# First norm and best-row search of a decoder layer joined into one program, with its loads and splits placed inside self attention

### Which function is being tuned?

```python
def _layernorm(x, axis=-1, eps=1e-05):
    m = jnp.mean(x, axis=axis, keepdims=True)
    v = jnp.var(x, axis=axis, keepdims=True)
    return (x - m) / jnp.sqrt(v + eps)

# self attention ends:
    out = jnp.einsum('bhqk,bhkd->bhqd', attn, v)
    out = out.transpose(0, 2, 1, 3).reshape(B, T, D)
    return jnp.einsum('btd,ed->bte', out, Wo_w) + Wo_b

# cross attention begins:
    qp = jnp.einsum('bld,ed->ble', q, Wq)
    scores = jnp.einsum('bld,bmd->blm', qp, kv)
    idx = jnp.argmax(scores, axis=-1)
    mem = jnp.take_along_axis(kv, idx[..., None], axis=1)
    mkv = jnp.einsum('bld,ed->ble', mem, Wkv)
    mk, mv = jnp.split(mkv, 2, axis=-1)
    ...

x = _layernorm(x + _L0_attn_ref(x, ...))
x = _layernorm(x + _L0_xattn_ref(x, ctx_1024, ...))
x = _layernorm(x + _L0_ffn_ref(x, ...))
```

### What was edited?

The blocks of the first norm and of the search become one block, with PSUM banks shared between them. The weights of the first norm, the bias, x, the query and key weights and the context are loaded while self attention runs; GpSimd splits the operands at the start of unit 7 and adds the bias to x at unit 11. To make room, group 3 of self attention reuses the buffers of group 0, and its loads wait for group 0's end. In the joined block the square root on ScalarE and the reciprocal on VectorE become one power on GpSimd, the normalising moves from VectorE (`tensor_scalar`) to ScalarE (`activation` with scale and offset), the transposed output has two slots instead of four, and the last two chunks' transposes stand beside the first products of the search. The zeroing of parts of w2 at the start of the cross attention block moves from VectorE to ScalarE.

```diff
         tri_b = sb(top, "tri_b", [P, P], BF16)
         ones_b = sb(top, "ones_b", [P, P], BF16)
         below_b = sb(top, "below_b", [P, P], BF16)
 
-        consts_in = sem("consts_in")
-
+        consts_in, extras_in, extras_made = sem("consts_in"), sem("extras_in"), sem("extras_made")
+
+        search = ExitStack()
+        wo_sb = sb(search, "wo_sb", [P, KD, D])
+        bo_sb = sb(search, "bo_sb", [P, D])
+        ctx2 = [sb(search, f"ctx2_{n}", [P, KD, MP2], F32R) for n in ("first", "rest")]
+        xwq_sb = [sb(search, f"xwq_{n}", [P, KD, D], F32R) for n in ("first", "rest")]
+        wkv_sb = [sb(search, f"xwkv_{n}", [P, KD, 2 * DK], F32R) for n in ("first", "rest")]
 
         att = ExitStack()
...
@@ -440,14 +410,24 @@
                                 sp.wait_ge(shift_ready, u + 1)
                                 for b, dst in enumerate(work["shift_to"]):
                                     sp.dma_start(dst, shift[:, u % 2, b]).then_inc(shift_in[u % 2], 16)
-                                if NC <= u + 2 < len(loads):
+                                if u in (2, 3):
                                     load(u + 2)
-                                if u == len(loads) and pieces:
-                                    load_pieces(sp, pieces, raw, piece_in, split_done)
+                                if u == 5:
+                                    sp.wait_ge(probs_used, first_of[NC])
+                                    load(NC + 2)
+                                if u == 6:
+                                    for dst, there in extras:
+                                        sp.dma_start(dst, there).then_inc(extras_in, 16)
+                                if u == 7:
+                                    for n, (there, _, _) in enumerate(extra_parts):
+                                        if n >= 2:
+                                            sp.wait_ge(extras_made, 2 * (n - 1))
+                                        sp.dma_start(extra_raw(n), there).then_inc(raw_in[n % 2], 16)
                             for i in range(2):
                                 sp.wait_ge(shift_in[i], 16 * len(works))
-
-                        either(sp, program)
+                            sp.wait_ge(extras_in, 16 * len(extras))
...
+                                if st["first"] and st["unit"] in extra_work:
+                                    extra_work[st["unit"]](pool)
...
+                stack_q += [sb(stage, f"stack_q{g}", [P, NC, GH, C], BF16) for g in range(1, NG - 1)] + stack_q
+                stack_k += [sb(stage, f"stack_k{g}", [P, GH, T], BF16) for g in range(1, NG - 1)] + stack_k
...
+                extra_parts = [(kt_view(there), to[0][:], to[1][:]) for there, to in ((xwq, xwq_sb), (xwkv, wkv_sb))]
+                for k in range(KD):
+                    for a in range(0, MP2, MP2 // 3):
+                        extra_parts.append((ctxT[k * P:(k + 1) * P, a:a + MP2 // 3].rearrange("(o p) d -> p o d", o=1),
+                                            ctx2[0][:, k:k + 1, a:a + MP2 // 3], ctx2[1][:, k:k + 1, a:a + MP2 // 3]))
+                extras = [(wo_sb[:], kt_view(wo)), (bo_sb[:], bo.rearrange("(a n) -> a n", a=1).to_broadcast([P, D])),
+                          (x_sb[:], x.rearrange("(n p) d -> p n d", p=P))]
+
+                def extra_raw(n):
+                    _, first, _ = extra_parts[n]
+                    return raw[:, n % 2, 0:first.shape[1] * first.shape[2]].rearrange("p (a d) -> p a d", d=first.shape[2])
+
+                def split_extras(pool):
+                    pool.wait_ge(s_set, NC * (NG - 1))
+                    for n, (_, first, rest) in enumerate(extra_parts):
+                        pool.wait_ge(raw_in[n % 2], 16 * (n // 2 + 1))
+                        nc.gpsimd.tensor_copy(first, extra_raw(n)).then_inc(extras_made, 1)
+                        pool.wait_ge(extras_made, 2 * n + 1)
+                        nc.gpsimd.tensor_tensor(rest, extra_raw(n), first.bitcast(F32), ALU.subtract).then_inc(extras_made, 1)
+
+                def add_bias(pool):
+                    pool.wait_ge(extras_in, 16 * len(extras))
+                    pool.wait_ge(extras_made, 2 * len(extra_parts))
                     for c in range(NC):
...
+                        mine = x_sb[:, TC * c:TC * (c + 1)]
+                        nc.gpsimd.tensor_tensor(mine, mine, bo_sb[:].rearrange("p (o d) -> p o d", o=1).to_broadcast([P, TC, D]),
+                                                ALU.add).then_inc(extras_made, 1)
+
+                attention("self", stage, [(steps, works)], [stack_k[g][KS:KS + 2, :, c * C:(c + 1) * C] for g in range(NG - 1) for c in range(NC)], loads,
+                          lambda u: o_unit(*chunks[u]), extras, extra_parts, extra_raw, raw_in, {7: split_extras, 11: add_bias})
...
-        def deviation(act, c, rstd, var_ready, std_ready):
-            act.wait_ge(var_ready, c + 1)
-            nc.scalar.activation(rstd[:, TC * c:TC * (c + 1)], rstd[:, TC * c:TC * (c + 1)], ACT.Sqrt).then_inc(std_ready, 1)
-
-        def normalise(dve, link, c, x_sb, mv, rstd, std_ready, normed):
-            dve.wait_ge(std_ready, c + 1)
-            link(nc.vector.reciprocal(rstd[:, TC * c:TC * (c + 1)], rstd[:, TC * c:TC * (c + 1)]))
-            for n in range(TC * c, TC * (c + 1)):
-                nc.vector.tensor_scalar(x_sb[:, n], x_sb[:, n], mv[:, n, 0:1], rstd[:, n:n + 1],
-                                        ALU.subtract, ALU.mult).then_inc(normed, 1)
...
+                banks = psum(search, "search_banks", [P, 8, C])
+                pp, pq, pc, pa = banks[:, 0:4], banks[:, 4:6], banks[:, 6], banks[:, 7]
+                py, pt, pk, pkv = banks[:, 0:2], banks[:, 6:8], banks[:, 4:6], banks[:, 4]
...
+                        def root(c):
+                            mine = rstd[:, TC * c:TC * (c + 1)]
+                            pool.wait_ge(n1_var_ready, c + 1)
+                            nc.gpsimd.tensor_tensor(mine, mine, minus_half[:], ALU.pow).then_inc(n1_rstd_ready, 1)
...
+                        turns(0, 0)
+                        turns(0, 1)
+                        projected(0)
+                        cross_keys()
+                        turns(0, 2)
+                        projected(1)
+                        cross_values()
+                        turns(0, 3)
+                        projected(2)
+                        turns(1, 0)
+                        projected(3)
+                        turns(1, 1)
+                        u = 0
+                        for n in range(NT):
+                            for i in ahead[n]:
+                                project(i)
+                            if n == 0:
+                                turns(1, 2)
+                                pe.wait_ge(y_read, NT)
+                            if n % TC == 0:
+                                pe.wait_ge(qp_ready, KD * (n // TC + 1))
+                            for a, b in cols:
+                                if u >= 4:
+                                    pe.wait_ge(near_copied, u - 3)
+                                for k in range(KD):
+                                    mm = product(pp[:, u % 4, 0:b - a], [q[:, k, n * P:(n + 1) * P] for q in qp],
+                                                 [w[:, k, a:b] for w in ctx2], k == 0, k == KD - 1)
+                                mm.then_inc(near_ready, 1)
+                                u += 1
+                            if n == 0:
+                                turns(1, 3)
+                            if n == 2:
+                                pe.wait_ge(set2, 6)
+                                pe.wait_ge(rest_read, KD * NC)
+                                nc.tensor.matmul(pc[:, 0:MT], zeros_b[:, 0:P], zeros_b[:, 0:MT], start=True, stop=False, skip_group_check=True)
+                            if n >= 2:
+                                tally(n - 2)
...
+                        def normalise(c):
+                            act.wait_ge(n1_offset_ready, c + 1)
+                            for n in range(TC * c, TC * (c + 1)):
+                                nc.scalar.activation(x_sb[:, n], x_sb[:, n], ACT.Identity, bias=n1_offset[:, n:n + 1],
+                                                     scale=rstd[:, n:n + 1]).then_inc(n1_normed, 1)
...
+                        turned_over(0, 0)
+                        turned_over(0, 1)
+                        keys_copied()
+                        turned_over(0, 2)
+                        act.wait_ge(mk_copied, len(mk_cols))
+                        act.wait_ge(mk_split, 1)
+                        nc.scalar.copy(mk_parts[:, 0], mk[0:DK, :]).then_inc(mk_split, 1)
+                        turned_over(0, 3)
+                        normalise(0)
+                        turned_over(1, 0)
+                        normalise(1)
+                        turned_over(1, 1)
+                        normalise(2)
+                        u = 0
```

(94 more changed lines are left out.)

751 lines of the change are left out of this document (300 added, 451 removed).

### What did one profiled run look like?

One profiled execution on the slowest core, in us unless ns is written; L12 is line 12 of the kernel. 1 busy time (PEld: TensorE's weight loads), 2 busy tenths in 40 slices (PEclk: granted clock), 3 DMA queues, 4 the chain that ended last, 5 costly groups with the idle time before them and its releaser, 6 DMA issues. The chain is left out here.

```text
span 1221.4 us, 17952 instructions
## 1 busy us (share of the span) xinstructions
PE 1027.8 (84%) x6184; PEld 511.1 (42%) x6184; DVE 884.5 (72%) x1794; ACT 585.6 (48%) x805; POOL 286.7 (23%) x268
## 2 busy tenths in 40 slices
PE   7639999999999999976499957989989768889960
PEld 4312333333333333235278841332323216678860
DVE  5739999887899888207279989988878824745545
ACT  1311466666666666752344312755556542333322
POOL 6721101211021100015400026522010122332225
PEclk9866999999999999987699966999989988989995
DMA  5540379800000000012111013401111001242225
GB/s 193 158 132 1 42 78 109 86 2 2 1 2 1 1 1 1 2 58 89 39 53 52 1 30 128 139 27 59 31 40 36 19 33 46 69 143 69 74 77 171
DMA packets 60265, 70.04 MB, mean 57 GB/s; under 512 B 10316, under 2 KB 53708, under 8 KB 60172
## 3 DMA queue, kind: packets, MB, share of 16 engines
q1 hardware_dynamic: 54652, 57.40, 20.0%
q0 software_dynamic: 3408, 9.34, 2.1%
q10 hardware_dynamic: 2112, 2.10, 0.5%
HBM read 45.37 MB, written 22.85 MB: 56 GB/s over the span
## 5 line engine op out<-in xcount | busy, mean ns | idle before, releaser
L601 DVE TENSOR_REDUCE self_piece_max<-self_max 128x1 f32<-128x512 f32 (+3 forms) x640 | 349.3, 604 | 46.3 <-PE self_max L503 25.4
L568 ACT ACTIVATE self_probs<-self_scores 128x1024 f32<-128x1024 f32 (+3 forms) x320 | 274.1, 896 | 193.5 <-PE self_scores L522 192.6
L503 PE MATMUL self_max<-stack_k,stack_q 96*128 96x512 bf16 (+3 forms) x640 | 209.2, 365 | 6.2 <-DVE self_piece_max L601 3.5
L1733 DVE TENSOR_REDUCE cross_piece_max<-banks 128x1 f32<-128x512 f32 x256 | 163.8, 683 | 26.2 <-PE banks L1624 24.4
L1701 ACT ACTIVATE cross_probs<-banks 128x1024 f32<-128x1024 f32 x128 | 126.6, 1022 | 106.8 <-PE banks L1647 104.7
L522 PE MATMUL self_scores<-stack_q,stack_k 98*128 98x512 bf16 (+3 forms) x640 | 170.4, 350 | 4.4 <-DMA stack_q<-self_shift 3.1
L533 PE MATMUL self_out<-self_probs,V 128*17 128x512 f32 (+3 forms) x1280 | 148.8, 537 | 2.6 <-ACT self_probs L568 2.0
L503 PEld LDWEIGHTS self_max<-stack_k,stack_q 96*128 96x128 bf16 x640 | 62.2, 98 | 173.6 <-DVE self_piece_max L601 131.3
L469 POOL TENSOR_SCALAR_AFFINE_SELECT self_probs<-self_probs 128x512 f32<-128x512 f32 x64 | 40.6, 634 | 399.0 <-ACT self_probs L568 398.7
L1624 PE MATMUL banks<-kx_few,stackx 97*128 97x512 bf16 x256 | 96.2, 416 | 23.5 <-DVE cross_piece_max L1733 14.5
L1647 PE MATMUL banks<-stackx,kx_few 99*128 99x512 bf16 x256 | 78.6, 391 | 1.3 <-DMA stackx<-cross_shift 1.2
(11 more groups left out here) (317 smaller groups left out, 1576.2 us busy)
## 6 DMA issues: line engine op xcount, KB each, us to landing
stack_q<-qparts SPq DMA_DIRECT2D x96, 64.0 KB, 9.1
stackx<-xparts SPq DMA_DIRECT2D x96, 64.0 KB, 2.3
xin<-sent SPq DMA_DIRECT2D x39, 129.0 KB, 2.1
stack_k<-kparts SPq DMA_DIRECT2D x18, 256.0 KB, 15.2
qparts<-parts SPq DMA_DIRECT2D x8, 384.0 KB, 2.6
kparts<-parts SPq DMA_DIRECT2D x8, 384.0 KB, 3.1
xparts<-xparts_sb SPq DMA_DIRECT2D x8, 384.0 KB, 2.7
o_tok<-in_w SPq DMA_DIRECT2D x4, 768.0 KB, 5.1
```

The source lines that it names most:

```text
L503: mm = nc.tensor.matmul(slot[:, 0:pc["w"]], pc["lhsT"], pc["rhs"], start=True, stop=not pc["diag"])
L568: nc.scalar.activation(probs[:, i % 3, 2 * pair:2 * pair + 2, st["off"]:C], ps[:, 2 * pair:2 * pair + 2, st["off"]:C], ACT.Exp, scale=SCAL ...
L601: nc.vector.tensor_reduce(piece_max[:, u % 2, pc["row"], pc["at"]:pc["at"] + 1], slot[:, 0:pc["w"]], AX.X, ALU.max).then_inc(side_read, 1)
L1733: nc.vector.tensor_reduce(piece_max[:, u % 2, pc["row"], pc["at"]:pc["at"] + 1], slot[:, 0:pc["w"]], AX.X, ALU.max).then_inc(side_read, 1)
```

### How long did it take before?

| | before |
|---|---|
| time, median of 3 runs | 1233.79 us (1233.34 to 1235.40) |
| time of the profiled execution | 1223.16 us |
| its span | 1221.4 us |
| mean granted TensorE clock | 0.912 of full speed |
| PE, DVE, ACT, POOL busy | 84%, 72%, 48%, 23% |

### What was expected?

Between self attention and the search a chain of waits, not a full engine, sets the time. Four terms make 29.6 us, with 2 us more from the clock and 2 us back: 1204 us, range 1193 to 1215 us.

### Faster or slower?

The edit saved 2.9% of the run time.

| | before | after |
|---|---|---|
| time, median | 1234.01 us (1233.34 to 1235.40) | 1198.22 us (1195.82 to 1199.54) |
| ratio to before, 95% interval | | 0.9706 (0.9689 to 0.9724) |
| profiled execution, its span | 1223.16, 1221.4 us | 1199.54, 1197.8 us |
| mean granted TensorE clock | 0.912 | 0.918 |

What follows compares the result with a forecast made beforehand.

Steps and rivals of the forecast that it cites:

- The first residual: Before the first residual VectorE is idle 8.02 us; waiting only for the first Wo product, it should start 3 us earlier.
- The slowed normalising: Four normalising operations took 7.99 us beside GpSimd's splits, 1.38 without; on ScalarE, splits gone, 6.6 us leave the chain.
- The idle time between the blocks: TensorE idles 16.95 us between the blocks; in one block the query product follows the transposes after some 2 us, giving 15.
- The zeroing: At cross attention's start VectorE's reductions wait behind its zeroing of w2; 5 us go.
- the new work in self attention: Loads, splits and bias placed in self attention should cost little, since reductions out of PSUM don't slow beside GpSimd.
- the forecast's strongest way to a slower kernel: GpSimd's splits slow VectorE's reductions 5.8 times: 96 us more, kernel about 1280 us; slower given 0.04.
- The warmer clock: After the removed idle time a warmer clock may add 2 us of gain.
- The work moved into the search: Transposes and normalising pushed into the full search take 2 us back.

### Why the forecast held, and which of its terms were mis-sized

**Main cause.** The time went out of the stretch between self attention and the first product of the search. From the end of self attention to the first query product the kernel took 64.7 us before and 27.8 us after, 36.9 us less; every other stretch moved by 5.2 us or less when the second profile of the unchanged kernel is the one compared. Early loads and splits and the zeroing, put into the old kernel alone, gave 12 to 14 us (1219.73 us, against 1231.96 us for the unchanged kernel timed beside it and 1234.01 us for the one above). The joined block with its new order gave the other 21 to 24 us. Cutting the changed kernel into two blocks again, with the last key splits and their store ahead of the cut, put back 11.8 us (1210.01 us) and a wait of 16.18 us of TensorE; cutting it with those splits behind the cut put back 3.0 us (1201.24 us). So it is less the block boundary itself than the work that had to be finished ahead of it. Part of that is order: in the first of these two kernels GpSimd took up the last key splits at 576.42 us, behind its last power for the norm, although ScalarE had the keys' first part ready at 561.51 us. Whether two blocks with these splits taken up earlier would do as well as one was not tried.

**The first residual, 3 us: right.** It was said that VectorE's wait would end with TensorE's product about 3 us earlier. The wait went from 8.02 to 5.00 us, and was 3.3 to 5.1 us in the six kernels with the early loads.

**The slowed normalising, 6.6 us: right in cause, short in size.** It was said that four operations took 7.99 us only because GpSimd was splitting beside them. With the early splits alone and the normalising still on VectorE, the same four took 1.38 us. But TensorE had waited behind those four as well, and the whole stretch from the first residual to the query product shrank from 56.64 to 47.55 us, 9.1 us. In the kernel before:

```profile
563.01 6.13 POOL L126 TENSOR_TENSOR ctx_rest<-n_raw,ctx_first 128x1602 fp32r<-128x1602 f32 x2
...
569.67 3.78 PE L772 MATMUL n_py<-n_w,n_oT 128*128 128x256 f32 x8 [9.53 <-DVE x_sb L817]
```

By the Trainium skill (SBUF — State Buffer, "Who interferes with whom"), VectorE's copies, casts and tensor_scalar operations can take a port pair that they share with GpSimd, and whichever comes second blocks, while on trn2 tensor_reduce never contends. The runs agree: 1.38 against 7.99 us for the normalising, 1.06 against 3.46 us for marking a chosen row, and no slowing of the reductions.

**The idle time between the blocks, 15 us: right in place, and it was not all gain.** Cutting the changed kernel in two with the key splits ahead of the cut lengthened the path from self attention to the query product by 15.1 us, as forecast. Yet the whole kernel grew by only 11.8 us, mainly since the key splits left the search: with them inside, the search takes 108.41 us, without them 104.27.

**The zeroing, 5 us: right.** From the end of the search to the first reduction of cross attention it took 12.29 us before, 7.12 after, and 12.30 with the zeroing back on VectorE. The timed runs of that last kernel rose by 10.1 us; only 5.2 of them are shown to come from it.

**What the sum left out: the order of the work, about 8 to 10 us.** The prediction's three terms for this stretch were 3, 6.6 and 15 us, 24.6 in all, and it lost 36.9 us: they priced waits and not the new order. With early loads in the old order the kernel took 1219.73 us, and with the new order and ScalarE's normalising, still in two blocks, 1210.01 us. The new order puts the cross keys between the first and the second Wo product, where TensorE would wait for VectorE, and moves the normalising off VectorE, which carries the residuals, the statistics and the rests. The second part alone is worth 2 to 4 us (1202.31 us with it on VectorE, of which 1.5 us lie in the untouched self attention). That the rest is the early keys is only argued from the order: the power on GpSimd and the last two chunks' transposes, which moved behind the cut, were not tested apart.

**What it took as free and was not: self attention, 4.3 to 5.5 us at one place.** It was said that the new work in self attention should cost little. The splits themselves cost nothing. VectorE's reductions in the changed kernel, first in a stretch with GpSimd's splits and then in one without (busy us, mean ns, idle before):

```profile
L573 DVE TENSOR_REDUCE self_piece_max<-self_max 128x1 f32<-128x512 f32 (+3 forms) x25 | 14.2, 616 | 2.3 <-PE self_max L475 2.3
```

```profile
L573 DVE TENSOR_REDUCE self_piece_max<-self_max 128x1 f32<-128x512 f32 (+3 forms) x29 | 16.1, 615 | 2.6 <-PE self_max L475 1.8 <-PE self_max L477 0.8
```

616 ns against 615 ns, so the forecast's strongest way to a slower kernel, 96 us of slowed reductions, did not come about. (On top of the forecast of 1204 us those 96 us would give 1300 us, and not the 1280 that it named.) But the room for the early data was made by letting the last head group reuse the first group's buffers, and so its loads start only when the first group has ended. The small shift store of unit 6 was issued behind them, and TensorE waited for it in the changed kernel:

```profile
265.34 0.61 PE L494 MATMUL self_scores<-stack_q,stack_k 98*128 98x512 bf16 x2 [2.80 <-DMA stack_q<-self_shift]
```

These two transfers landed 16.8 to 17.1 us after issue; the median of their kind is 1.7 us. The same wait of 2.7 to 3.0 us stands in all six kernels with that reuse and in neither profile of the kernel without it. There, too, four such stores landed late (17.5 to 23.9 us after issue), but TensorE did not wait for them. A spell at a granted clock of 0.50 went with it: some 3 us behind the wait in the changed kernel (0.58 and 0.56 in the windows 266 to 268 and 268 to 270) and in two others, some 7 us, from before the end of the wait, in the other three (0.50 from 266 to 272 with the zeroing on VectorE). Wait and slow clock together moved VectorE's reductions back by 4.3 to 4.5 us in the first three and by 5.3 to 5.5 us in the others, counted against the same reductions of the kernel before; behind this place nothing more is lost. The end of self attention shows only 3.3 us (545.14 against 541.87) because the changed kernel's profile had been 1.1 us ahead until then. By the Trainium skill (DMA: Bandwidth & Descriptors, "Queues, rings and completion order"), each DMA engine takes descriptors in the order of the ring, which agrees with a small store landing late behind 30 larger loads: the last of these loads landed at 264.90 us, the two stores at 264.38 and 265.29 us. That another order of issue would win it back was not tried.

**The warmer clock, 2 us: about right. The work moved into the search, 2 us back: too small.** From the query product to VectorE's first search for a maximum (MAX8) the kernel before has two spells at a granted clock of 0.50, up to 610 and from 613.4 to 616.6 us, the changed kernel one, from 580.4 to 583.7 us. At 0.50 the products start every 0.43 us, at 1.00 every 0.23 us, so a spell of 3.3 us costs some 1.5 us (an estimate from these rows), and one of them has gone. Yet the stretch took 13.45 and 13.97 us before and 13.23 after: the transposes of the last two chunks and the normalising of the last now stand in it, and that they took most of the gain up is argued and not tested. The search behind it grew by 4.8 us; 4.1 of them are the key splits, which the prediction hadn't put there.

In all, the terms left out on the gaining side were larger than those on the losing side, and the kernel came out 6 us faster than forecast, inside the range. That the two kinds partly cancelled is luck: the stretch up to the query product gained 12.3 us more than its three terms, and self attention and the search took about 8 us away.

### What carries over to other kernels?

A block boundary costs little by itself (3 us here); what costs is the last chain that has to end ahead of it (9 us more). Look for work that nothing needs yet, give it to a later stretch, and then look at which VectorE operations GpSimd's work will stand beside there: in these kernels the casts and tensor_scalar operations on SBUF took two to six times as long, the reductions out of PSUM did not. When loads move, look also at the small stores behind them in the same queue, and at who waits for those. Before an unexplained stretch of a profile is put down to a change, profile the old kernel twice: here one untouched stretch of 280 us differed by 9 us between two profiles of the same code.

### What did the hardware show that was not expected?

TensorE fell to half its clock behind a wait of only 1.88 us. Windows of the changed kernel: start and end, length, busy time of PE, PEld, DVE, ACT and POOL, then granted clock, DMA share and GB/s:

```profile
576.00:578.00 2.00, 1.06 (x8) 0.85 (x8) 0.75 (x2) 2.00 (x5) 2.00 (x1) 1.00 0.00 0
578.00:580.00 2.00, 0.72 (x3) 0.65 (x4) 2.00 (x4) 0.96 (x3) 1.86 (x3) 1.00 0.00 0
580.00:581.00 1.00, 1.00 (x4) 0.81 (x4) 1.00 (x3) 0.90 (x3) 0.94 (x2) 0.68 0.00 0
581.00:582.00 1.00, 1.00 (x4) 0.72 (x3) 0.98 (x2) 1.00 (x4) 0.92 (x2) 0.50 0.01 5
582.00:583.00 1.00, 1.00 (x4) 0.80 (x3) 0.00 (x0) 1.00 (x4) 0.80 (x1) 0.50 0.98 333
583.00:584.00 1.00, 1.00 (x4) 0.76 (x4) 0.94 (x2) 1.00 (x4) 0.00 (x0) 0.61 0.97 349
584.00:586.00 2.00, 2.00 (x15) 1.79 (x14) 0.35 (x1) 1.18 (x3) 0.00 (x0) 1.00 0.14 50
```

TensorE was busy 1.78 of the 4 us up to 580, at the 2.4 GHz level (1.00); then, fully busy, it ran at 0.50, the 1.2 GHz level, from 581 to 583, and had 1.00 back by 584. The same stretch of the kernel before, behind 16.95 us of idle TensorE:

```profile
608.00:610.00 2.00, 2.00 (x6) 1.61 (x5) 0.00 (x0) 0.52 (x2) 1.48 (x2) 0.50 0.00 0
610.00:612.00 2.00, 1.15 (x5) 0.57 (x4) 1.29 (x2) 1.37 (x4) 0.00 (x0) 1.00 0.00 0
612.00:614.00 2.00, 0.89 (x3) 0.74 (x4) 1.64 (x3) 1.09 (x3) 0.00 (x0) 0.86 0.00 0
614.00:616.00 2.00, 2.00 (x6) 1.53 (x5) 0.94 (x2) 0.48 (x2) 0.00 (x0) 0.50 0.40 133
616.00:618.00 2.00, 2.00 (x8) 1.60 (x7) 0.00 (x0) 0.65 (x2) 0.00 (x0) 0.79 0.76 261
```

It has a slow spell behind the long idle time and a second one behind the short wait at 611 to 613. So a short wait left a slow spell as long as the busy part of the one behind the 17 us, and the change took away only one of the two.

The second surprise is that self attention, the same program in six kernels, ended anywhere from 545.14 to 547.85 us. The traces show where: until 263 us its reductions stand between 1.1 us ahead of and 0.6 us behind those of the kernel before, and the one late store near 265 us then costs 4.3 to 5.5 us, more where the slow clock behind it lasts longer; after that the distances stay as they are. Why the slow clock lasts longer in some of them stays open.
